# A sigmoid written as one plus a hyperbolic tangent, and one slot order for a whole batch, in a fused attention and soft-mixture kernel

### What does this kernel compute?

```python
# attention, 16 heads of 16 columns; THRESH = 0.29514, SHARP = 15
q = l2norm(split_heads(layernorm(x) @ Wq)); k = l2norm(split_heads(layernorm(x) @ Wk)); v = split_heads(x @ Wv)
align = einsum('bhtd,bhsd->bhts', q, k)
resonance = sigmoid((align - THRESH) * SHARP)
gate_q = einsum('bhtd,d->bht', q, gq); gate_k = einsum('bhsd,d->bhs', k, gk)
modulation = resonance * gate_q[..., :, None] * gate_k[..., None, :]
collapse = einsum('bhts,bhsd->bhtd', modulation, v)
x = layernorm(x + (collapse @ Wo + bo))
# soft mixture of 16 experts with 16 slots each
xn = layernorm(x) * gamma + beta
logits = einsum('bnd,des->bnes', l2norm(xn) * scale, l2norm(mu))
dispatch = softmax(logits, over rows n); combine = softmax(logits, over all 256 slots)
slot_in = einsum('bnd,bnes->besd', xn, dispatch)
slot_out = gelu(slot_in @ w1 + b1) @ w2 + b2
out = layernorm(x + einsum('besd,bnes->bnd', slot_out, combine))
```

### What was edited?

The resonance is computed from sigmoid(x) = (1 + tanh(x/2)) / 2. ACT writes the tangent alone. The missing "one" is a sum of the gated values over all 512 keys: POOL adds the four chunks of `vpad` (three adds a batch), PE multiplies the sum by a column of -0.5 (two products with one column), DVE doubles it into `value_sum`, and the gating of the collapsed sums subtracts it from `coll_ps` (the minus sign gives the plus); the query gate is scaled by one half. The four row exponentials of a batch are taken one in each slot, behind the copy of the transposed logits; the two column exponentials stay at the end of slot j = 2. In slot j = 3 PE and ACT have the order of the other slots. The buffer `xr` has two chunks where it had four, to make room; its load and its bias add come one slot later.

```diff
-        xr = sb("xr", [P, 4, D])
+        xr = sb("xr", [P, 2, D])
+        value_acc = sb("value_acc", [P, KC, P])
...
-                    c = s - 2
+                    c = s - 3
                     if chunk_ok(c):
 
-                        if c >= 4:
-                            sp.wait_ge(y_step, per_slot(i, 3 * (c - 4) + 1, 3))
+                        if c >= 2:
+                            sp.wait_ge(y_step, per_slot(i, 3 * (c - 2) + 1, 3))
...
# POOL
+                def add_values(i, c):
+                    b, j = c // TC, c % TC
+                    split = lambda k: vpad[:, b % 2, k, :, :].rearrange("p a (o d) -> p a o d", d=HD)[:, :, 0:3:2, :]
+                    total = value_acc[:, :, :].rearrange("p k (a o d) -> p (k a) o d", o=2, d=HD)
+                    pool.wait_ge(v_gated, per_slot(i, c + 1))
+                    if j == 1 and b >= 1:
+                        pool.wait_ge(value_sum_ready, per_batch(i, b))
+                    if j > 1:
+                        pool.wait_ge(value_acc_step, per_batch(i, 3 * b + j - 1, 3))
+                    nc.gpsimd.tensor_tensor(total, split(0) if j == 1 else total, split(j), ALU.add).then_inc(value_acc_step, 1)
...
-                    c = s - 3
+                    c = s - 4
                     if chunk_ok(c):
...
                         power(xrn[:, c % 2:c % 2 + 1], xss[:, c % 2, 1:2], 1).then_inc(xrn_ready, 1)
+                    if chunk_ok(s + 3) and s % TC != 1:
+                        add_values(i, s + 3)
...
# ACT
-                        nc.scalar.activation(res[:, u, 2 * t:2 * t + 2, :], score_ps[t][:, :, :], ACT.Sigmoid,
-                                             bias=-THRESH * SHARP, scale=SHARP).then_inc(sig_done, 1)
+                        nc.scalar.activation(res[:, u, 2 * t:2 * t + 2, :], score_ps[t][:, :, :], ACT.Tanh,
+                                             bias=-THRESH * SHARP / 2, scale=SHARP / 2).then_inc(sig_done, 1)
...
+                def row_softmax(i, c):
+                    b, t = c // TC, c % TC
+                    act.wait_ge(log_step, per_slot(i, c + 1))
+                    if b >= 2 and t == 0:
+                        act.wait_ge(crec_ready, per_batch(i, b - 1))
+                    nc.scalar.activation(logit[:, b % 2, t, :], logit[:, b % 2, t, :], ACT.Exp, scale=-1.0,
+                                         bias=rmin[:, b % 2, t:t + 1], accum_out=csum[:, b % 2, t:t + 1]).then_inc(row_exp, 1)
+
+                def column_softmax(i, b):
+                    act.wait_ge(soft_max, per_batch(i, b + 1))
+                    for k in range(KC):
+                        nc.scalar.activation(logitT[:, b % 2, k, :], logitT[:, b % 2, k, :], ACT.Exp, scale=-1.0,
+                                             bias=cmin[:, k:k + 1], accum_out=esum[:, b % 2, k:k + 1]).then_inc(col_exp, 1)
...
-                    if attn and j != 3:
+                    if attn:
                         sigmoid(i, s, 1)
...
-                    if attn and j == 3:
-                        sigmoid(i, s, 1)
+                    if attn and chunk_ok(s - 7):
+                        row_softmax(i, s - 7)
...
-                        nc.scalar.activation(gate_q[:, half, :], f1[:, :], ACT.Copy, scale=1.0 / (GATE_SCALE * W_SCALE * W_SCALE))\
+                        nc.scalar.activation(gate_q[:, half, :], f1[:, :], ACT.Copy, scale=0.5 / (GATE_SCALE * W_SCALE * W_SCALE))\
...
-                    if batch_ok(b) and j == 2:
-                        act.wait_ge(log_step, per_batch(i, TC * (b + 1), TC))
-                        if b >= 2:
-                            act.wait_ge(crec_ready, per_batch(i, b - 1))
-                        for t in range(TC):
-                            nc.scalar.activation(logit[:, b % 2, t, :], logit[:, b % 2, t, :], ACT.Exp,
-                                                 scale=-1.0, bias=rmin[:, b % 2, t:t + 1], accum_out=csum[:, b % 2, t:t + 1]).then_inc(soft_exp, 1)
-                        act.wait_ge(soft_max, per_batch(i, b + 1))
-                        for k in range(KC):
-                            nc.scalar.activation(logitT[:, b % 2, k, :], logitT[:, b % 2, k, :], ACT.Exp,
-                                                 scale=-1.0, bias=cmin[:, k:k + 1], accum_out=esum[:, b % 2, k:k + 1]).then_inc(soft_exp, 1)
+                    if batch_ok(b) and j == 2 and attn:
+                        column_softmax(i, b)
...
+                    if not attn and chunk_ok(s - 7):
+                        row_softmax(i, s - 7)
+                    if not attn and batch_ok(b) and j == 2:
+                        column_softmax(i, b)
...
# PE
+                    if c >= 9 and c % TC == 1:
+                        pe.wait_ge(value_sum_copied, per_batch(i, c // TC - 1))
...
+                def sum_values(i, b):
+                    pe.wait_ge(value_acc_step, per_batch(i, 3 * (b + 1), 3))
+                    pe.wait_ge(v_shifted, per_slot(i, min(TC * b + 8, NCH)))
+                    for half in range(KC):
+                        last = nc.tensor.matmul(value_sum_ps[:, half:half + 1], value_acc[:, half, :], minus_half[:, 0:1],
+                                                start=True, stop=True)
+                    last.then_inc(value_sum_ready, 1)
...
-                    if attn and j != 3:
+                    if attn:
                         scores(i, s, 1)
...
-                    if attn and j != 3:
+                    if attn:
                         scores(i, s, 2)
-                    if attn and j == 3:
-                        scores(i, s, 1)
+                    if attn and j == 1:
+                        sum_values(i, b)
                     if chunk_ok(s + 7):
                         project_v(i, s + 7)
                     if chunk_ok(s - 6):
                         logits(i, s - 6)
-                    if attn and j == 3:
-                        scores(i, s, 2)
...
-                    if chunk_ok(s + 7) and j != 3:
+                    if chunk_ok(s + 7):
                         project_qk(i, s, s + 7)
                     if attn:
                         weighted_sum(i, s, 1)
-                    if chunk_ok(s + 7) and j == 3:
-                        project_qk(i, s, s + 7)
...
# DVE
-                    nc.vector.tensor_tensor(coll[:, b % 2, half, :], coll_ps[:, :], gate_q[:, half, :], ALU.mult)\
+                    dve.wait_ge(value_sum_copied, per_batch(i, b + 1))
+                    nc.vector.scalar_tensor_tensor(out=coll[:, b % 2, half, :], in0=coll_ps[:, :], scalar=value_sum[:, half:half + 1],
+                                                   in1=gate_q[:, half, :], op0=ALU.subtract, op1=ALU.mult)\
                         .then_inc(coll_done, 1)
+                def copy_value_sum(i, b):
+                    dve.wait_ge(value_sum_ready, per_batch(i, b + 1))
+                    if b >= 1:
+                        dve.wait_ge(coll_done, per_batch(i, 2 * b, 2))
+                    nc.vector.tensor_scalar(value_sum[:], value_sum_ps, 2.0, None, ALU.mult).then_inc(value_sum_copied, 1)
```

More of the change, by code:

```diff
@@ L136, in seq_block_kernel @@
         mu_whole = res[:, 2, 1, :].rearrange("p (k n) -> p k n", k=KC)
+        value_sum = sb("value_sum", [P, 2])
         gate_q = sb("gate_q", [P, 2, T])
         coll = sb("coll", [P, 2, 2, T])
-        xr = sb("xr", [P, 4, D])
+        xr = sb("xr", [P, 2, D])
+        value_acc = sb("value_acc", [P, KC, P])
         y = sb("y", [P, 2, D])
@@ L174, in seq_block_kernel @@
         b0 = ps("b0", [P, 512])
+        value_sum_ps = f0[:, D + H:D + H + 2]
         TAIL = NCH
@@ L198, in seq_block_kernel @@
         x_loaded = [sem(f"x_loaded{k}") for k in range(4)]
-        xr_loaded = [sem(f"xr_loaded{k}") for k in range(4)]
+        xr_loaded = [sem(f"xr_loaded{k}") for k in range(2)]
         x1_stored = [sem(f"x1_stored{k}") for k in range(2)]
@@ L218, in seq_block_kernel @@
         logT_ready, logT_copied = sem("logT_ready"), sem("logT_copied")
-        soft_max, soft_exp, esum_ready, crec_ready = sem("soft_max"), sem("soft_exp"), sem("esum_ready"), sem("crec_ready")
+        soft_max, esum_ready, crec_ready = sem("soft_max"), sem("esum_ready"), sem("crec_ready")
+        row_exp, col_exp = sem("row_exp"), sem("col_exp")
+        value_sum_ready, value_sum_copied = sem("value_sum_ready"), sem("value_sum_copied")
+        value_acc_step = sem("value_acc_step")
         disp_turned = sem("disp_turned")
@@ L452, in slot @@
                         transpose_z(i, s + 8)
-                    c = s - 2
+                    c = s - 3
                     if chunk_ok(c):
-                        if c >= 4:
-                            sp.wait_ge(y_step, per_slot(i, 3 * (c - 4) + 1, 3))
-                        sp.dma_start(xr[:, c % 4, :], x_rows[bass.ds(per_slot(i, c * P, P), P), :])\
-                            .then_inc(xr_loaded[c % 4], 16)
+                        if c >= 2:
+                            sp.wait_ge(y_step, per_slot(i, 3 * (c - 2) + 1, 3))
```

(18 more changed lines are left out.)

### Where does the old version spend its time?

How to read it: one execution, slowest core, us unless ns; L and a number is a source line. 1 busy time by engine, 2 the same in 40 slices (tenths; PEclk the granted TensorE clock), 3 DMA queues, 4 the chain that set the end, 5 groups by cost and what they waited for, 6 DMA issues and landing times.

```text
span 1036.5 us, 20300 instructions
## 1 busy us (share of the span) xinstructions
PE 866.1 (84%) x5940; PEld 350.2 (34%) x5940; DVE 783.3 (76%) x2345; ACT 724.0 (70%) x1041; POOL 749.4 (72%) x1195
## 2 busy tenths in 40 slices
PE   4479999788888888888889798888888978896875
PEld 2222333233333232323334233323332323354553
DVE  6666789787887787877887688788786954577755
ACT  0268878778686858686777678686868796853664
POOL 4997899786878778786878687878877842435544
PEclk9679999998989899999999899999999989998998
DMA  4353545364746455455646364646564658286993
GB/s 115 78 106 77 102 94 111 77 133 106 133 112 125 99 113 123 101 127 106 138 87 129 74 132 112 126 97 129 113 115 105 127 117 159 67 226 195 292 360 108
DMA packets 328022, 130.78 MB, mean 126 GB/s; under 512 B 280032, under 2 KB 323840, under 8 KB 327936
## 3 DMA queue, kind: packets, MB, share of 16 engines
q1 hardware_dynamic: 317152, 120.23, 52.5%
q10 hardware_dynamic: 10784, 9.58, 2.9%
HBM read 37.49 MB, written 25.17 MB: 60 GB/s over the span
## 4 chain that ended last, share of the span: by engine, by line
POOL 26%; issue 25%; PE 21%; ACT 13%; DVE 12%; DMA 1%; POOLq 1%; SPq 1%; ACTq 0%; DVEq 0%
POOL rn L507 8%; ACT res L662 7%; PE coll_ps L853 6%; PE f L879 4%; PE score L836 3%; POOL xr L580 3%; PE f L976 2%; POOL rstd L507 2%; POOL yrstd L507 2%; PE b L931 2%; POOL xrn L507 2%; PE b L879 1%; PE score L1080 1%; ACT res L773 1%; DVE obn L1552 1%
## 5 line engine op out<-in xcount | busy, mean ns | idle before, releaser
L662 ACT ACTIVATE res<-score 128x1024 f32<-128x1024 f32 x512 | 490.1, 1028 | 136.0 <-PE score L836 135.4
L507 POOL TENSOR_TENSOR rn<-sums,minus_half 128x32 f32<-128x32 f32 x64 | 360.5, 5632 | 30.3 <-DVE sums L1247 30.3
L853 PE MATMUL coll_ps<-res,vpad 128*32 128x512 f32 x2048 | 271.2, 609 | 0.0
L836 PE MATMUL score<-stack 64*128 64x512 f16 x1024 | 178.0, 401 | 72.7 <-ACT res L662 71.7
L836 PEld LDWEIGHTS score<-stack 64*128 64x128 f16 x1024 | 38.5, 94 | 243.6 <-ACT res L662 194.9
L879 PE MATMUL f<-wqk_hi,zT 128*128 128x512 f16 x256 | 91.4, 399 | 0.0
L513 POOL TENSOR_TENSOR yvar<-ymv,ln_eps 128x1 f32<-128x1 f32 x64 | 14.7, 230 | 100.0 <-DVE ymv L1308 99.2
L879 PE MATMUL f<-wv_hi,zT 128*128 128x272 f16 x256 | 69.0, 329 | 20.6 <-DVE v_raw L1227 18.8
L1243 DVE TENSOR_REDUCE sums<-sqg 128x32 f32<-128x512 f32 x64 | 43.6, 682 | 49.9 <-ACT sqg L708 49.9
L853 PEld LDWEIGHTS coll_ps<-res,vpad 128*32 128x32 f32 x2048 | 45.1, 109 | 87.0 <-issue 67.0
L507 POOL TENSOR_TENSOR xrn<-xss,minus_half 128x1 f32<-128x1 f32 x64 | 39.1, 610 | 47.8 <-DVE xss L1337 47.8
(11 more groups left out here) (184 smaller groups left out, 1750.0 us busy)
## 6 DMA issues: line engine op xcount, KB each, us to landing
xs<-in_L_attn_x_dram SPq DMA_DIRECT2D x64, 128.0 KB, 3.0
xr<-in_L_attn_x_dram SPq DMA_DIRECT2D x64, 128.0 KB, 2.3
x_scratch<-x SPq DMA_DIRECT2D x64, 128.0 KB, 2.1
combine_scratch<-combT SPq DMA_DIRECT2D x16, 512.0 KB, 3.5
out_dram<-res ACTq DMA_DIRECT2D x16, 512.0 KB, 4.5
stack<-x_scratch SPq DMA_DIRECT2D x8, 512.0 KB, 5.7
stack<-combine_scratch SPq DMA_DIRECT2D x8, 512.0 KB, 6.3
res<-x_scratch SPq DMA_DIRECT2D x8, 512.0 KB, 6.4
```

Source lines behind the costliest of these rows:

```text
L507: return nc.gpsimd.tensor_tensor(dst, src, minus_half[:, 0:n], ALU.pow)
L662: nc.scalar.activation(res[:, u, 2 * t:2 * t + 2, :], score_ps[t][:, :, :], ACT.Sigmoid, bias=-THRESH * SHARP, scale=SHARP).then_inc(sig_d ...
L836: last = nc.tensor.matmul(score_ps[t][:, odd, :], stack[rows, b % 2, 1, pair, k * P:(k + 1) * P], stack[rows, b % 2, 0, pair, :], start=Tr ...
L853: last = nc.tensor.matmul(coll_ps[32 * q:32 * q + 32, :], vpad[:, b % 2, k, pair, HD * odd:HD * odd + 2 * HD], res[:, 2 * (w // 2) + q // ...
```

### What were the times without the change?

| what | value |
|---|---|
| time, median of 3 runs | 1041.84 us (1038.3 to 1042.39) |
| the profiled execution's own time | 1038.26 us |
| its span in the profile | 1036.5 us |
| PE busy | 866.1 us (84%) |
| PE weight loads busy | 350.2 us (34%) |
| DVE busy | 783.3 us (76%) |
| ACT busy | 724.0 us (70%) |
| POOL busy | 749.4 us (72%) |
| mean granted clock of TensorE | 0.936 |
| sigmoid, L662, 512 instructions | 490.1 us on ACT, 1028 ns each |
| power for the head norms (`rn`), L507, 64 instructions | 360.5 us on POOL, 5632 ns each |

### Faster or slower?

The edit saved 0.99% of the run time.

The kernel after took 1030.22 us (median of 4 runs, 1028.95 to 1031.85), the kernel before beside it 1040.3 us. The ratio is 0.9901 with a 95% interval of 0.9882 to 0.9919: faster by 1%, a little less than half of the 22 us forecast. The profiled execution had a span of 1030.0 us; the mean granted clock was 0.935, as before (0.936).

What follows compares the result with a forecast made beforehand. No engine is full: a PE-ACT slot pipeline of 54.43 us a batch, stretched where its order breaks. Won 3.1 us, less 0.9 and 0.6, nets 1.6 us; over 14 batches 1041.8 - 22 = 1020 us, range 1000 to 1040.

Steps and rivals of the forecast that it cites:

- 22 us forecast: Whole kernel: net gain of 1.6 us a batch over some 14 batches of full flow, 1041.8 to 1020 us.
- two loads go in each batch: End of the third slot on ACT: two table loads of 1.28 us vanish, 2.57 us of ACT a batch.
- PE's wait of 1.8 us behind the burst: After ACT's two loads around six exponentials ending the third slot: PE's 1.82 us wait for the sigmoid is won.
- 1.3 us of lost clock: Slot behind the burst, clock 0.85: of about 1.4 us extra PE time, 1.3 us a batch is won.
- the 14 batches that the forecast counted: Some 14 batches of full flow, each gaining 1.6 us net; fill and drain unchanged.
- The row exponentials in the middle of each slot: A 0.51 us exponential ahead of the third tangent delays the fourth score product, costing 0.9 us a batch.
- The sum of values costs PE 0.6 us a batch: Two one-column products on PE, bounded by the 305 ns of a 128x128 fp32 product, cost 0.6 us.
- GpSimd's three adds fall into its idle time: Three more 128x256 adds at 995 ns, 3 us a batch, fall into GpSimd's idle 10.5 us.
- Fill and drain stay as they are: Pipeline's start and end: unchanged, so only the batches of full flow gain.
- The strongest way to the other side: PE waits for GpSimd's last add and column sum, about 2 us a batch: about 1048 us; slower by over 0.5%, 0.13.

### Why the forecast of a gain held and over half of its size did not come

The main cause of the 1% (1040.3 to 1030.2 us) is the table. With the sigmoid replaced by the tangent and nothing else (the added one left out), the kernel took 1006.7 us against 1040.1 us: where tangent and exponential take turns no table is loaded, 30 loads of 1.28 us fell to 1, and the rest of the change gave back 23.5 us of the 33.4 us so won. One after another: the new order 4.0 us (1010.7), the bias add one slot later 10.3 us (1021.0), two residual chunks with a later load 7.9 us (1028.9), the sum of values 1.3 us (1030.2; not resolved by the ranges, and 9.6 us where the residual buffer is as before, as the two overlap). What held the gain to less than half of the forecast is GpSimd's later bias add and the two-chunk residual buffer: with both put back and nothing else changed, the kernel took 1020.3 us.

- *Tangent and exponential share a table, so two loads go in each batch.* Right. The Trainium skill, page "ScalarE: Activation LUTs", section "Table sets: the hidden batching unit", lists tanh in the set of exp, and the trace agrees: the loads that alternate between the resonance and the exponentials are gone. The same page of the skill, section "What ACT_TABLE_LOAD costs", adds a drain to 1283 ns for about 2.66 us a switch. The trace agrees with the 1283 ns and shows no drain: the load started at 452.60 us, 0.02 us behind the end of the sigmoid before it, and the exponential behind it 1.29 us after the load had (452.60 to 453.89 us), so about 1.3 us is what a switch cost ACT.
- *PE's wait of 1.8 us behind the burst and 1.3 us of lost clock are won, 3.1 us a batch.* Too large. The wait did go, in the tangent alone and in after. Together the loads were worth 33.4 us / 16 = 2.1 us a batch, or 2.4 us over the 14 batches that the forecast counted, in place of 3.1 us. The clock came in full only in the kernel with the tangent alone (mean granted clock 0.97 over 240 to 780 us, against 0.94 before); in the one batch compared, burst to burst, both kernels had 0.97, and the 2.0 us won there were wait. With the new order and none of the added work the clock was 0.95, and in after it is 0.95 too: the slot behind the burst rose from 0.85 to 1.00, but in the batch looked at the next one fell to 0.80 behind a wait of 2.33 us for VectorE's residual. In this batch a clock loss was won in one place and made in the next.
- *The row exponentials in the middle of each slot delay the fourth score product by 0.9 us a batch.* The sign is right for the order as a whole, the size not: it costs 4.0 us without the sum of values, 0.25 us a batch, and 1.6 us, unresolved, with it. How much of that is the row exponentials' was not measured, as the one order of PE and ACT came with them. The new order, half of what this change is named for, won nothing that the runs can show.
- *The sum of values costs PE 0.6 us a batch, and GpSimd's three adds fall into its idle time.* PE's four products took 0.61 us in the batch looked at, as priced, and with the old buffer the whole sum of values cost 9.6 us / 16 = 0.6 us a batch. That these are the same 0.6 us is not shown: the shares of PE, VectorE and GpSimd were not tried apart. GpSimd's time was not all idle; in the fill, where it runs almost without a gap, the sum cost 2.0 us between the two traces with the old buffer (201.8 to 203.8 us).
- *Fill and drain stay as they are.* This step failed, and with it the sum. The fill (up to the 7th of 32 copies of the query gates) went from 202.2 to 210.1 us. The prediction put nothing down for the residual buffer of two chunks, nor for the smallest line of the diff, `c = s - 4` for `c = s - 3` in GpSimd's bias add. That line made VectorE's residual wait for the end of GpSimd's slot, and GpSimd's next slot wait for that residual: 12.64 us a slot in the fill where it had been 11.35, and 10.3 us of the kernel when the place of the add alone was changed. In the drain the load into a buffer of two chunks held the DMA queue, with all that stood behind it, for up to 3.6 us, and the drain was 6.8 us longer than with four chunks; as the tangent alone had shortened it by 7.8 us, to 243.7, little of that is left (249.8 against 251.5 us before).
- *The strongest way to the other side: PE waits about 2 us a batch for the last add of values.* It did not come: in the whole run PE's weight loads waited 2.9 us for GpSimd's adds, and its products 0.4 us.

The 1020 us of the forecast are what the change takes with the residual buffer of four chunks and its old place of the add: 1020.3 us. The step left out cost 9.9 us in the whole kernel. That 1020.3 meets 1020 so closely is luck, as two sizes missed against each other: the loads won 33.4 us where the forecast had 14 x 3.1 = 43 us, and the new order cost 4.0 us without the sum of values, or 1.6 us, unresolved, with it, where the forecast had 14 x 0.9 = 13 us for the row exponentials.

### What carries over to other kernels?

Look in the page for table loads that repeat with every round of a pipeline, and for a function of the other's set that computes the same: ask first what that alone is worth, then what each thing that comes with it costs, since here the tangent won 33 us and what came with it lost 23. In a software pipeline, do not take the move of an operation by one slot as free: write down who needs its result first, and whether that one feeds the next slot of the engine that was moved; the ring so closed here made a slot of the fill 1.3 us longer. A shallower buffer can cost where its load waits in a queue in front of transfers that others wait for, and as here that may be in the drain alone.

### What did the runs show of the hardware that was not expected?

- PE's one-column fp32 products with a 128x128 stationary operand took 250 ns each at the median and their weight loads 190 ns, near the 318 ns of a product with 128 columns.
- GpSimd's bias add of 128x256 took 730 ns at the median, between 718 and 1454 ns; the adds of values, of the same size but through a view with gaps (two runs of 16 out of every 48 columns), were no slower at the median (732 and 734 ns).
- The time that the table loads cost the kernel (33.4 us) was 90% of their own duration (29 x 1.283 = 37.2 us), on an engine that was busy 70% of the span and that waited 136 us for PE's score products. Here, where two engines hand a buffer back and forth, the average of idle time did not say what a stall is worth.
